# Vision tower, two attention stages: one GpSimd instruction masks the keys of four images, and the second attention's softmax reads its scores from PSUM

## The chip, the cores and the metric

The kernel runs on one core of one Trainium2 chip. The metric is device time in microseconds of one execution; three timed runs of the kernel before are shown, and one execution was taken by the hardware profiler. Engines are named as in the profile: PE is TensorE (matmuls), PEld its weight loads, DVE is VectorE, ACT is ScalarE, POOL is GpSimd, SP is SyncE.

## The reference

The computation is a small vision tower on 128 images: a convolutional tokenizer, then a causal attention with rotary positions, then a layer with a plain attention and a mixture of eight experts, two for each token. Each image has 26 tokens of 192 numbers, with 12 heads of 16.

```python
h = _L0_tok_ref(x, ...)                                   # convolutions -> 25 tokens of 192
h = concatenate([cls_tok, h])                             # 26 tokens
h = h + _L0_attn_ref(_layernorm(h), ...)                  # first attention
h = h + _L0_ffn_ref(_layernorm(h), ...)                   # second attention and the experts

# first attention
q = q * cos + rotate_half(q) * sin ; k likewise
att = softmax(where(causal, q @ k.T * D ** -0.5, -inf)) ; y = att @ v

# second attention: no rotation, no mask
attn = softmax(q @ k.T * scale) ; o = attn @ v
```

## The kernel before

The program has three parts in order of time: the tokenizer (to about 870 us), the two attentions with their norms (about 900 to 1110 us, and 1185 to 1362 us), and the experts. All is in float32. Every engine has its own instruction list, written out by hand, and waits on semaphores; the order on each engine is the order of the code. There is no planner.

Both attentions are emitted by the same functions `attention(a)`, with a = 0 and a = 1. The 128 images are taken in 8 groups `t` of 16 images (`NITS`), and each group in 4 subgroups `sub` of 4 images, so that an attention has 32 subgroups, numbered n. One subgroup passes through the engines like this:

- POOL, `keys`: builds `kbd`, the block-diagonal keys. A half h holds 6 heads of 16 rows, 96 partitions. For each image the 96x26 keys are repeated in 6 column groups, and a 0/1 table `headmask` keeps in column group g only the rows of head g. One image of one half is 96x156 numbers. `kbd` has two buffers; `keys` of subgroup n waits for `s_mm` (the score matmuls of n-2 are done), and at the first subgroup of a group also for `qk_ready` (all queries and keys of the group are there).
- PE, `scores`: 8 matmuls for 4 images and 2 halves (each shows as two instructions in the profile, line 808), into one of four PSUM banks. Before line 808 it waits for `kbd_ready` and `s_out`.
- DVE, `softmax`: in the first attention the causal mask is added on the way from PSUM to the SBUF tile `P` (line 1299), in the second a plain copy stands there (line 1301). Then the row maximum (line 1303), and the difference (line 1305, a tensor_tensor).
- ACT, `exps` (line 1087), then DVE, `normalise`: sum (line 1311), reciprocal (line 1313), product (line 1315, a tensor_tensor).
- PE transposes P (line 829), ACT copies it out (line 1099), PE multiplies it with block-diagonal values `vbd` (line 841), ACT copies the outputs (lines 1109 and 1111). `vbd` is made on DVE in `values` (line 1321, a tensor_tensor of 104x768 numbers).

Beside this each turn of the loop makes one quarter of the queries and keys of a later group: PE `qk` (line 795), which in the second attention ACT copies out (line 1080); in the first attention there are twice as many matmuls, and DVE rotates them (`rotate`: line 1286 twice, from PSUM, and the sum on line 1289, a tensor_tensor of two SBUF tiles).

The order in one turn is, on PE: transposes of n, scores of n+2, `qk`, outputs of n. On DVE: softmax of n+2, `values` of n+1, normalise of n+2, and in the first attention one `rotate`. The last seven turns of an attention have no `qk` and no `rotate`.

Of the kernel before, what the change touches and what calls it, by code (L numbers as in the profile page):

```python
# [32 lines left out]
ALU = mybir.AluOpType  # L33
AX_X = mybir.AxisListType.X
# [22 lines left out]
NTOK = 26  # L57
# [27 lines left out]
def bc(ap, dim, n):  # L85

    a = ap.unsqueeze(dim)
    shape = list(a.shape)
    shape[dim] = n
    return a.broadcast_to(shape)  # L90
# [69 lines left out]
def vit_tower(nc, A, out):  # L160
# [5 lines left out]
    with ExitStack() as ctx:  # L166
# [8 lines left out]
        headmask = sb("headmask", [96, 6])  # L175
# [51 lines left out]
        qkT = [sb(f"qkT{u}", [96, 4, NTOK, BI], to=att) for u in range(2)]  # L227
# [11 lines left out]
        kbd = [sb(f"kbd{u}", [96, 2, 4, 6 * NTOK], to=small) for u in range(2)]  # L239
# [3 lines left out]
        smax = sb("smax", [128, HEADS], to=small)  # L243
# [130 lines left out]
        s_out = sem("s_out")  # L374
        s_shift = sem("s_shift")
        sm = sem("softmax_stat")
# [173 lines left out]
        @block.gpsimd  # L550
        def _(pool):
            pool.sem_inc(cleared, 1)

            def step(i, k):

                pool.wait_ge(gelu3_done, 3 * (SPS * i + k + 1) + 6)
                pool.wait_ge(conv1_steps, SPS * i + k + 1)
                pool.sem_inc(pool_turn, 1)
                for r in range(GRPR[k % NGRP]):
                    patch(pool, k, r, 1)  # L560

            for k in range(2):
                step(0, k)
            with pool.Fori(0, NSB - 1) as i:
                for k in range(2, SPS + 2):
                    step(i, k)
            for k in range(2, SPS):
                step(NSB - 1, k)


            pool.wait_ge(conv3_mm, len(pairs))
            pool.memset(NT[96:128, :, :, :], 0.0).then_inc(rows_cleared, 1)
            pool.wait_ge(rows_cleared, 1)
            pool.memset(NT[96:97, :, :, :], 1.0)
            pool.memset(ot1[64:65, :, :], 1.0).then_inc(ones_set, 1)
            for a in range(2):
                def keys(t, u, sub):

                    n = 4 * (t + NITS * a) + sub
                    if sub == 0:  # L580
                        pool.wait_ge(qk_ready, 4 * (t + NITS * a + 1))
                    pool.wait_ge(s_mm, n + 1)
                    for h in range(2):
                        for j in range(4):
                            last = pool.tensor_tensor(  # L585
                                kbd[sub % 2][:, h, j, :].rearrange("p (g k) -> p g k", g=6),
                                bc(qkT[u][:, 2 + h, :, 4 * sub + j], 1, 6),
                                bc(headmask[:], 2, NTOK), ALU.mult)
                    last.then_inc(kbd_ready, 1)

                with pool.Fori(0, NITS // 2) as i:
                    for u in range(2):
                        for sub in range(4):
                            keys(2 * i + u, u, sub)


            for k, (s0, m) in enumerate(PARTS):
                for j in range(TOPK):
                    pool.wait_ge(ids_ready, k + j + 1)
                    pool.wait_ge(pos_ready, TOPK * k + j + 1)  # L600
                    for s in range(s0, s0 + m):
                        pool.indirect_dma_start(sorted_x[:], bass.IndirectOffsetOnAxis(ap=pos[:, j, s:s + 1], axis=0),  # L602
                                                XS[:, s, :], None).then_inc(sorted_x_in, 16)
                    if j == 0:
                        pool.wait_ge(sorted_x_in, 16 * (TOPK * s0 + m))
                        pool.tensor_copy(XS[:, s0:s0 + m, E + 1:E + 2], g12[:, 1, s0:s0 + m].unsqueeze(2)).then_inc(ids_ready, 1)

            def scatter(i, v):

                t = 4 * i + v  # L610
                pool.wait_ge(y_ready, t + 1 + 2)
                pool.sem_inc(y_turn, 1)
                if v:
                    pool.wait_ge(y_out, 32 * t)
                pool.sem_inc(y_landed, 1)
                for a in range(2):
                    pool.indirect_dma_start(sums[:], bass.IndirectOffsetOnAxis(ap=dest[v % 4][:, a, 0:1], axis=0),  # L617
                                            yt[v % 2][:, a, :], None, compute_op=ALU.add).then_inc(y_out, 16)

            pool.wait_ge(w_resident, 32 * NEXP)  # L620
            pool.wait_ge(sorted_x_in, 16 * TOPK * NTOK)
            pool.wait_ge(filled, 16 * NEXP)
            pool.wait_ge(x_added, 1)
            pool.wait_ge(tiles_ready, 1)
            pool.wait_ge(sums_set, 32)
            run_tiles(pool, lambda i, v: scatter(i, v - 2) if started(i, v - 2) else None)
# [3 lines left out]
        def _(pe):  # L630
# [155 lines left out]
            def attention(a):  # L786
# [14 lines left out]
                def scores(t, u, sub):  # L801
                    n = 4 * (t + NITS * a) + sub
                    pe.wait_ge(kbd_ready, n + 1)
                    pe.wait_ge(s_out, n + 1)
                    v = sub % 2
                    for j in range(4):
                        for h in range(2):
                            last = pe.matmul(ps[32 * j:32 * j + NTOK, SBANK[sub], h * 156:(h + 1) * 156],  # L808
                                             qkT[u][:, h, :, 4 * sub + j], kbd[v][:, h, j, :],
                                             start=True, stop=True)  # L810
                    last.then_inc(s_mm, 1)
# [65 lines left out]
                for n, (s, m) in enumerate(pairs):  # L877
                    if a or n >= 2:
                        pe.wait_ge(proj_out, len(pairs) * a + n - 1)
                    for t in range(m):  # L880
                        o = ps[:, n % 2, t * E:(t + 1) * E]
                        pe.matmul(o, ot0[:, s + t, :], wp0[a][:], start=True, stop=False)  # L882
                        last = pe.matmul(o, ot1[:, s + t, :], wp1[a][:], start=False, stop=True)  # L883
# [312 lines left out]
        def _(dve):  # L1196
# [16 lines left out]
            for h in range(2):  # L1213
# [3 lines left out]
                last = dve.tensor_copy(dst[:, :, 1], src[:, :, 0])  # L1217
# [63 lines left out]
            def attention(a):  # L1281
# [10 lines left out]
                def softmax(t, sub):  # L1292
                    n = 4 * (t + NITS * a) + sub
                    Pv = P[sub]
                    S = ps[:, SBANK[sub], 0:HEADS * NTOK].rearrange("p (h k) -> p h k", k=NTOK)
                    base = 3 * n
                    dve.wait_ge(s_mm, n + 1 + 2)
                    if a == 0:
                        dve.tensor_tensor(Pv[:], S, bc(causal[:], 1, HEADS), ALU.add).then_inc(s_out, 1)
                    else:  # L1300
                        dve.tensor_copy(Pv[:], S).then_inc(s_out, 1)
                    dve.wait_ge(s_out, n + 1 + 4)
                    dve.tensor_reduce(smax[:], Pv[:], AX_X, ALU.max).then_inc(sm, 1)
                    dve.wait_ge(sm, base + 1)
                    dve.tensor_tensor(Pv[:], Pv[:], bc(smax[:], 2, NTOK), ALU.subtract).then_inc(s_shift, 1)  # L1305

                def normalise(t, sub):
                    n = 4 * (t + NITS * a) + sub
# [323 lines left out]
```

## Time and profile before

| what | value |
|---|---|
| median of 3 runs | 1811.66 us (1810.32 to 1812.03) |
| the profiled execution's own time | 1813.37 us |
| its span on the core | 1811.5 us |
| mean granted TensorE clock | 0.864 |
| PE / DVE / ACT / POOL busy | 78% / 78% / 49% / 39% of the span |

The busy shares are averages over three parts with different limits, so what the change is worth is read from stretches of the two attentions. In the rows below a time at the start of a row is in microseconds from the start of the span. "x16" is a count of instructions. What stands in square brackets is the idle time of the engine just before, and what ended it.

### The profile page before, as it was taken

How to read it: one execution, taken by the hardware profiler on the slowest of the kernel's cores; microseconds unless marked ns; L12 is line 12 of the kernel's file. 1: busy time of each engine (PE TensorE's matmuls, PEld its weight loads, DVE VectorE, ACT ScalarE, POOL GpSimd, SP SyncE). 2: the span in 40 equal slices, each digit the busy share in tenths (PEclk: the TensorE clock that was granted, in tenths of full speed). 3: DMA queues.
4: the chain of work that ended last, by engine and by line, in shares of the span. 5: the costliest groups of instructions: out<-in, count | busy, mean ns of one | idle time of the engine just before them, and what ended most of it. 6: DMA issues, size and time to landing. Idle time of an engine off the chain costs nothing.

```text
span 1811.5 us, 33552 instructions
## 1 busy us (share of the span) xinstructions
PE 1418.5 (78%) x11529; PEld 879.4 (49%) x11529; DVE 1405.7 (78%) x1802; ACT 886.5 (49%) x1757; POOL 714.5 (39%) x1031
## 2 busy tenths in 40 slices
PE   3778888988888888867688988478878308999995
PEld 1333333443333433335545547454458307888884
DVE  2999998999989999982489895647775405888884
ACT  1677786787677778762312221233322104554551
POOL 0222322322232322321368883069980651333333
PEclk9889988797898998887899996699977558999998
DMA  3343433443343443421132230044314332333334
GB/s 113 96 106 105 121 102 92 112 109 105 100 114 101 113 111 104 121 51 25 57 70 51 51 57 1 21 104 71 60 29 177 123 125 47 57 57 58 55 57 83
DMA packets 132435, 149.97 MB, mean 83 GB/s; under 512 B 19991, under 2 KB 117089, under 8 KB 132129
## 3 DMA queue, kind: packets, MB, share of 16 engines
q1 hardware_dynamic: 107777, 115.02, 23.9%
q0 software_dynamic: 24544, 33.41, 10.4%
q8 instruction: 74, 1.21, 0.3%
q14 instruction: 40, 0.33, 0.1%
HBM read 83.85 MB, written 23.66 MB: 59 GB/s over the span
## 4 chain that ended last, share of the span: by engine, by line
DVE 36%; PE 33%; POOL 14%; issue 9%; ACT 4%; DMA 2%; SPq 2%; DVEq 0%; POOLq 0%; ACTq 0%
DVE acc L1240 29%; POOL kbd L585 10%; PE ps L922 5%; PE ps L942 4%; PE ps L650 4%; POOL sorted_x L602 3%; PE ps L926 3%; PE ps L795 2%; PE ps L820 2%; PE ps L943 2%; PE ps L705 1%; PE ps L882 1%; PE ps L883 1%; PE ps L908 1%; DVE rope L1286 1%
## 5 line engine op out<-in xcount | busy, mean ns | idle before, releaser
L1240 DVE SCALAR_TENSOR_TENSOR acc<-g,wdw,acc 128x1936 f32<-128x1936 f32 (+1 forms) x320 | 741.8, 2326 | 35.6 <-ACT acc L973 25.7
L431 POOL DMA_DIRECT2D patches<-g x392 | 217.5, 589 | 605.3 <-ACT g L996 571.6
L585 POOL TENSOR_TENSOR kbd<-qkT,headmask 96x156 f32<-96x156 f32 x512 | 321.5, 665 | 154.8 <-ACTq L1082 90.5
L650 PE MATMUL ps<-xin,w 45*64 45x384 f32 x2880 | 260.1, 514 | 40.5 <-DMA xin<-in_windows_dram 29.7
L669 PE MATMUL ps<-acc,wpw 64*64 64x384 f32 x960 | 134.8, 630 | 125.0 <-ACT acc L981 107.2
L650 PEld LDWEIGHTS ps<-xin,w 45*64 45x64 f32 x2880 | 127.4, 140 | 166.6 <-issue 85.1
L617 POOL DMA_INDIRECT sums<-yt,dest x66 | 105.8, 1603 | 209.5 <-DVE yt L1461 176.6
L968 ACT ACTIVATE g<-ps,sb 128x768 f32<-128x768 f32 x120 | 119.2, 994 | 126.2 <-PE ps L650 125.9
L996 ACT ACTIVATE g<-ps,bpw 128x192 f32<-128x192 f32 x480 | 155.2, 441 | 13.6 <-PE ps L674 12.6
L687 PE MATMUL ps<-patches,w 96*64 96x432 f32 (+1 forms) x608 | 142.0, 537 | 15.3 <-DMA patches<-g 9.2
L669 PEld LDWEIGHTS ps<-acc,wpw 64*64 64x64 f32 x960 | 48.0, 176 | 196.2 <-issue 189.3
L981 ACT ACTIVATE acc<-acc,sbdw 128x768 f32<-128x768 f32 x120 | 103.4, 925 | 71.9 <-DVE acc L1240 62.5
L1087 ACT ACTIVATE P<-P 128x312 f32<-128x312 f32 x64 | 29.7, 463 | 217.9 <-DVE P L1305 217.9
L674 PE MATMUL ps<-g,ident 64*64 64x384 f32 x960 | 128.3, 600 | 0.0
L942 PE MATMUL ps<-w2s,hh 128*128 128x384 f32 x396 | 118.5, 367 | 1.3 <-DVE yt L1458 1.3
L1011 ACT ACTIVATE h<-ps,sb 64x144 f32<-64x144 f32 (+2 forms) x200 | 110.9, 578 | 15.1 <-PE ps L687 12.2
L1172 ACT ACTIVATE hf<-ps,b1e 128x256 f32<-128x256 f32 x198 | 75.9, 483 | 81.6 <-PE ps L926 72.6
L795 PE MATMUL ps<-NT,wa 128*96 (+1 forms) x256 | 110.5, 561 | 3.1 <-DVE rope L1286 3.0
L973 ACT ACTIVATE acc<-g,wdw 128x768 f32<-128x768 f32 x120 | 103.0, 923 | 0.0
L687 PEld LDWEIGHTS ps<-patches,w 96*64 96x64 f32 x608 | 54.4, 150 | 96.1 <-issue 76.6
L943 PE MATMUL ps<-w2s,hl 128*128 128x192 f32 x396 | 99.1, 250 | 0.0
L808 PE MATMUL ps<-kbd,qkT 96*26 96x156 f32 x1024 | 55.6, 334 | 55.3 <-POOL kbd L585 54.9
(146 smaller groups left out, 2246.1 us busy)
## 6 DMA issues: line engine op xcount, KB each, us to landing
xin<-in_windows_dram SPq DMA_DIRECT2D x160, 236.2 KB
patches<-g SPq DMA_DIRECT2D x392, 54.0 KB
patches<-g POOLq DMA_DIRECT2D x392, 54.0 KB, 3.0
vrep<-all_values SPq DMA_DIRECT2D x64, 312.0 KB
W<-in_W_dram SPq DMA_DIRECT2D x16, 576.0 KB, 11.4
xt<-sorted_x SPq DMA_DIRECT2D x33, 194.0 KB, 2.7
all_values<-XS SPq DMA_DIRECT2D x26, 192.0 KB, 2.0
b2e<-in_L_ffn_b_dram SPq DMA_DIRECT2D x33, 96.0 KB, 2.9
```

The costliest lines, as they stand in the source:

```text
L431: eng.dma_start(patches[k % 2][:, h, r, :], g3[k % 2][row0:row0 + C1, r // RH2, :, :]).then_inc((q_loaded if h else p_loaded)[k % 2], 16)
L585: last = pool.tensor_tensor(kbd[sub % 2][:, h, j, :].rearrange("p (g k) -> p g k", g=6), bc(qkT[u][:, 2 + h, :, 4 * sub + j], 1, 6), bc(he ...
L650: last = pe.matmul(rowsof(64 * h, 64, 4 * j + 2 * side, 2), w0[rows, dx, :], xin[k % 2][rows, h, 2 * j:2 * j + 2, dx * BI:dx * BI + ROW], ...
L669: pe.matmul(rowsof(64 * c, 64, 4 * j + 2 * side, 2), wpw[rows, g, :], acc[u][rows, 4 * j + 2 * c:4 * j + 2 * c + 2, :], start=True, stop=F ...
L674: last = pe.matmul(rowsof(64 * c, 64, 4 * j + 2 * side, 2), ident[rows, rows], g0[u][rows, 4 * j + 2 * c:4 * j + 2 * c + 2, :], start=Fals ...
L687: last = pe.matmul(ps[64 * (c // 2):64 * (c // 2) + 64, 6 + c % 2, 0:n * 9 * BI], w1[:, h, :], patches[k % 2][:, h, 3 * c:3 * c + n, :], s ...
L795: last = pe.matmul(ps[0:96, (2 * m + rot if a == 0 else m) % 2, 0:NTOK * BI], w[:, h, 96 * m:96 * m + 96], NT[:, h, :, bass.ds(t * BI, BI) ...
L942: pe.matmul(bank[:, 0:2 * E], hi, w2s[u][:, c].rearrange("p a e -> p (a e)"), start=(c == 0), stop=False)
L943: last = pe.matmul(bank[:, 0:E], lo, w2s[u][:, c, 0, :], start=False, stop=(c == HC - 1))
L968: act.activation(g0[u][:, 4 * j:4 * j + 4], rowsof(0, LANES, 4 * j, 4), ACT.Gelu, bias=sb0[:, 1:2], scale=sb0[:, 0:1]).then_inc(gelu0_done, 1)
L996: last = act.activation(dst, src, ACT.Gelu, bias=bpw[:, k % NGRP, side:side + 1])
L1240: ins = dve.scalar_tensor_tensor(o, src, w, o, ALU.mult, ALU.add)
```

## The change

Three edits. In `keys`, the loop over the four images of a half is replaced by one instruction with one more dimension (image j), so that a subgroup takes 2 instructions of 96x624 numbers where it took 8 of 96x156. In `softmax` of the second attention the copy from PSUM is gone; the maximum and the difference read the PSUM bank, and the result still goes to `P`. In `scores` of the second attention the wait for `s_out` is replaced by one for `s_shift`: the bank may be written again once the difference of the subgroup four earlier has been taken.

```diff
                     for h in range(2):
-                        for j in range(4):
-                            last = pool.tensor_tensor(
-                                kbd[sub % 2][:, h, j, :].rearrange("p (g k) -> p g k", g=6),
-                                bc(qkT[u][:, 2 + h, :, 4 * sub + j], 1, 6),
-                                bc(headmask[:], 2, NTOK), ALU.mult)
+                        keys4 = qkT[u][:, 2 + h, :, 4 * sub:4 * sub + 4].rearrange("p k j -> p j k")
+                        last = pool.tensor_tensor(
+                            kbd[sub % 2][:, h].rearrange("p j (g k) -> p j g k", g=6),
+                            bc(keys4, 2, 6), bc(bc(headmask[:], 1, 4), 3, NTOK), ALU.mult)
                     last.then_inc(kbd_ready, 1)
...
                     pe.wait_ge(kbd_ready, n + 1)
-                    pe.wait_ge(s_out, n + 1)
+                    if a == 0:
+                        pe.wait_ge(s_out, n + 1)
+                    else:
+                        pe.wait_ge(s_shift, n - 3)
...
                     if a == 0:
                         dve.tensor_tensor(Pv[:], S, bc(causal[:], 1, HEADS), ALU.add).then_inc(s_out, 1)
-                    else:
-                        dve.tensor_copy(Pv[:], S).then_inc(s_out, 1)
-                    dve.wait_ge(s_out, n + 1 + 4)
-                    dve.tensor_reduce(smax[:], Pv[:], AX_X, ALU.max).then_inc(sm, 1)
+                        dve.wait_ge(s_out, n + 1 + 4)
+                        S = Pv[:]
+                    dve.tensor_reduce(smax[:], S, AX_X, ALU.max).then_inc(sm, 1)
                     dve.wait_ge(sm, base + 1)
-                    dve.tensor_tensor(Pv[:], Pv[:], bc(smax[:], 2, NTOK), ALU.subtract).then_inc(s_shift, 1)
+                    dve.tensor_tensor(Pv[:], S, bc(smax[:], 2, NTOK), ALU.subtract).then_inc(s_shift, 1)
```

On DVE, one turn late in the second attention, before (what stands in brackets is the semaphore that an instruction waits for; `softmax_stat` is the one between two steps of a softmax on DVE itself):

```order
L1301 COPY P<-ps 128x312 [waits s_mm]
L1302 REGISTER_ALU
L1303 TENSOR_REDUCE smax<-P 128x12 [waits s_out]
L1304 ISA
L1305 TENSOR_TENSOR P<-P,smax 128x312 [waits softmax_stat]
L1321 TENSOR_TENSOR vbd<-vrep,vmask 104x768
L1311 TENSOR_REDUCE ssum<-P 128x12 [waits s_exp]
L1312 REGISTER_ALU
L1313 RECIPROCAL srec<-ssum 128x12 [waits softmax_stat]
L1314 REGISTER_ALU
L1315 TENSOR_TENSOR P<-P,srec 128x312 [waits softmax_stat]
```

The same turn now (the lines of the code are one further down):

```order
L1304 TENSOR_REDUCE smax<-ps 128x12 [waits s_mm]
L1305 ISA
L1306 TENSOR_TENSOR P<-ps,smax 128x312 [waits softmax_stat]
L1322 TENSOR_TENSOR vbd<-vrep,vmask 104x768
L1312 TENSOR_REDUCE ssum<-P 128x12 [waits s_exp]
L1313 REGISTER_ALU
L1314 RECIPROCAL srec<-ssum 128x12 [waits softmax_stat]
L1315 REGISTER_ALU
L1316 TENSOR_TENSOR P<-P,srec 128x312 [waits softmax_stat]
```

The copy and its hand-over are gone, the maximum now waits for the scores itself, and the difference has one operand in PSUM. Nothing changes its place. On POOL, the first subgroups of an attention's loop differ in this way (8 instructions of 156 columns become 2 of 624, with the same waits between the subgroups):

```order
-L585 TENSOR_TENSOR kbd<-qkT,headmask 96x156 x8
+L585 TENSOR_TENSOR kbd<-qkT,headmask 96x624 x2
-L585 TENSOR_TENSOR kbd<-qkT,headmask 96x156 x8
+L585 TENSOR_TENSOR kbd<-qkT,headmask 96x624 x2
-L585 TENSOR_TENSOR kbd<-qkT,headmask 96x156 x8
+L585 TENSOR_TENSOR kbd<-qkT,headmask 96x624 x2
```

## Rows read from the trace of the kernel before

**Rows 1.** The page: the chain that ended last, by line.
```profile
DVE acc L1240 29%; POOL kbd L585 10%; PE ps L922 5%; PE ps L942 4%; PE ps L650 4%; POOL sorted_x L602 3%; PE ps L926 3%; PE ps L795 2%; PE ps L820 2%; PE ps L943 2%; PE ps L705 1%; PE ps L882 1%; PE ps L883 1%; PE ps L908 1%; DVE rope L1286 1%
```
**Rows 2.** The chain in 1185 to 1365 us (second attention): shares, and its longest pieces.
```profile
by line: POOL kbd L585 79.9%; issue 8.6%; PE ps L841 3.2%; PE ps L795 3.1%; PE ps L829 0.9%; PE ps L882 0.9%; PE ps L808 0.7%; PE ps L883 0.7%; PE ps L820 0.6%; ACT PT L1099 0.6%; ACT qkT L1080 0.3%; POOLq L591 0.2%; ACT ot L1109 0.1%; POOL
...
1344.23 7.47 POOL kbd L585 x11
```
**Rows 3.** Waits in 1185 to 1365 us: who waited for whom, total us, times, longest.
```profile
DVE P L1301 <- PE ps L808: 61.6, 29, 33.3
...
PE ps L808 <- POOL kbd L585: 36.0, 29, 3.3
```
**Rows 4.** Timeline of POOL from 1192.0 us: the first key instruction of the second attention.
```profile
1192.34 0.53 POOL L585 TENSOR_TENSOR kbd<-qkT,headmask 96x156 f32<-96x156 f32 x1 [90.46 <-ACTq L1082]
```
**Rows 5.** Timeline, 1255.9 to 1260.3 us: one turn of the second attention.
```profile
1256.09 0.79 PE L808 MATMUL ps<-kbd,qkT 96*26 96x156 f32 x16 [1.40 <-POOL kbd L585]
...
1256.96 0.48 DVE L1301 COPY P<-ps 128x312 f32<-128x312 f32 x1 [1.30 <-PE ps L808]
...
1257.99 0.80 DVE L1305 TENSOR_TENSOR P<-P,smax 128x312 f32<-128x312 f32 x1
...
1258.71 1.28 DVE L1321 TENSOR_TENSOR vbd<-vrep,vmask 104x768 f32<-104x768 f32 x1
...
1259.47 0.54 PE L829 MATMUL ps<-ident,P 128*104 128x128 f32 x3
```
**Rows 6.** Timeline of POOL beside that turn, three narrow windows.
```profile
1257.93 1.24 POOL L585 TENSOR_TENSOR kbd<-qkT,headmask 96x156 f32<-96x156 f32 x2
...
1258.41 1.96 POOL L585 TENSOR_TENSOR kbd<-qkT,headmask 96x156 f32<-96x156 f32 x2
...
1260.33 1.24 POOL L585 TENSOR_TENSOR kbd<-qkT,headmask 96x156 f32<-96x156 f32 x2
```
**Rows 7.** Timeline of POOL, 1086.56 to 1088.4 us, while DVE is idle.
```profile
1086.52 1.94 POOL L585 TENSOR_TENSOR kbd<-qkT,headmask 96x156 f32<-96x156 f32 x4
```
**Rows 8.** POOL's other tensor instructions, by shape: count, busy us, mean ns.
```profile
L606 POOL COPY XS<-g 128x14 f32<-128x14 f32 x1 | 0.2, 208 | 1.5 <-DMA sorted_x<-XS,pos 1.5
L606 POOL COPY XS<-g 128x12 f32<-128x12 f32 x1 | 0.2, 204 | 1.6 <-DMA sorted_x<-XS,pos 1.6
...
L1621 POOL MEMSET const-float32-0.0<- 128x1 f32 x1 | 0.1, 104 | 0.2 <-issue 0.2
```
**Rows 9.** Timeline of DVE from 1354.1 us, after POOL's last key.
```profile
1354.15 0.48 DVE L1305 TENSOR_TENSOR P<-P,smax 128x312 f32<-128x312 f32 x1
1354.56 0.95 DVE L1321 TENSOR_TENSOR vbd<-vrep,vmask 104x768 f32<-104x768 f32 x1
1355.42 0.47 DVE L1311 TENSOR_REDUCE ssum<-P 128x12 f32<-128x312 f32 x1
...
1356.19 0.48 DVE L1315 TENSOR_TENSOR P<-P,srec 128x312 f32<-128x312 f32 x1
1356.59 0.95 DVE L1321 TENSOR_TENSOR vbd<-vrep,vmask 104x768 f32<-104x768 f32 x1
```
**Rows 10.** DVE by shape in 985 to 1082 us (first attention): count, busy us, mean ns, idle before.
```profile
L1321 DVE TENSOR_TENSOR vbd<-vrep,vmask 104x768 f32<-104x768 f32 x16 | 19.8, 1235 | 0.0
L1289 DVE TENSOR_TENSOR qkT<-rope 96x416 f32<-96x416 f32 x16 | 11.3, 708 | 0.6
L1305 DVE TENSOR_TENSOR P<-P,smax 128x312 f32<-128x312 f32 x16 | 10.5, 655 | 0.6
...
L1299 DVE TENSOR_TENSOR P<-ps,causal 128x312 f32<-128x312 f32 x17 | 8.1, 474 | 4.5 <-PE ps L808 4.5
```
**Rows 11.** Timeline of DVE from 1030.1 us, first attention, while POOL is idle.
```profile
1033.28 0.59 DVE L1289 TENSOR_TENSOR qkT<-rope 96x416 f32<-96x416 f32 x1
```
**Rows 12.** One stretch: length, PE, PEld, DVE, ACT, POOL busy us, granted clock, DMA share, GB/s.
```profile
1192.00:1337.00 145.00, 112.76 (x1276) 67.33 (x1278) 110.44 (x195) 47.79 (x137) 144.66 (x233) 0.94 0.38 68
```
**Rows 13.** Waits in 1082 to 1110 us, the first attention's end.
```profile
DVE P L1299 <- PE ps L808: 5.6, 4, 2.8
```

## The prediction

> **What bounds the kernel now.** I read the page first, then the chain and the waits of the two attentions, then single turns. The chain of the page gives the key masking on POOL 10% of the span, second only to the convolution on DVE [rows 1]; the page's busy shares hide that, since POOL is at 39% over all. In 1185 to 1365 us POOL's key instructions alone are 79.9% of the chain [rows 2], PE's score matmuls wait 36.0 us for them, and DVE's copy waits 61.6 us for the scores (33.3 of it once, before the first) [rows 3]. The reader is to see there that the second attention is POOL's: from 1192 to 1337 us POOL is busy 144.66 of 145 us, in 233 instructions [rows 12], which is 145 x 8 / 233 = 4.98 us for a subgroup of 8. The first begins at 1192.34 [rows 4], the last ends at 1344.23 + 7.47 = 1351.70 [rows 2]: 159.4 us for 32 subgroups, again 4.98.
>
> One turn shows what stands behind the bound [rows 5]: from the start of the scores (1256.09) to the end of the transposes (1259.47 + 0.54 = 1260.01) PE works without a gap for **3.92 us**, then waits for POOL.
>
> The first attention is not POOL's in the same way. In 985 to 1082 us DVE waits for the scores only 4.5 us [rows 10]; it is DVE's, with PE close behind. Only its last turns, which have no rotation, wait for POOL: 5.6 us [rows 13].
>
> **What an instruction on POOL costs, and what it costs DVE.** While DVE is idle, four key instructions take 1.94 us with the last 0.52 long, so they start (1.94 - 0.52) / 3 = 0.47 to 0.48 us apart [rows 7]. Beside DVE they are slower, and so is DVE. Alone, the difference on line 1305 takes 0.48 us and the value product on line 1321 0.95 [rows 9]; in the turn of rows 5 they take 0.80 and 1.28. POOL's instructions of 1257.93 and 1258.41 end at 1259.17, 0.24 us later than two undisturbed ones (0.48 + 0.52 = 1.00), and from 1258.41 to 1260.33, again two instructions, 1.92 pass instead of 0.96; the next pair, beside the product on line 1315, is late by 0.24 [rows 6]. So a subgroup costs POOL 8 x 0.48 = 3.84, plus 0.24 beside the difference, 0.72 beside the values and 0.24 beside the product, together 5.04, which is the 4.98 of above.
>
> All three of these DVE instructions read two SBUF tiles, and each side seems to wait until the other's instruction is through: the difference began at 1257.99, 0.06 after a POOL instruction, and was 0.32 late, so that this instruction held it off for 0.38 of its 0.48 us. The Trainium skill says the same (SBUF - State Buffer, "Who interferes with whom"): a VectorE instruction with two SBUF inputs and a GpSimd one that reads SBUF exclude each other for the whole instruction, the second fully blocks. By this rule the longer instructions would also hold DVE off for longer, which speaks against the change; if the two only shared bandwidth, the waits would stay as they are and the gain would be some 13 us larger (below).
>
> **Part 1, eight instructions become two.** The trace has none of 96x624. Of 0.48 us for 156 columns a fixed part f does not grow. Bounds: f = 0 gives 4 x 0.48 = 1.92 us; COPYs of 12 and 14 columns take 204 and 208 ns [rows 8], that is 2 ns a column and f = 0.18, so 0.18 + 4 x 0.30 = 1.38; the MEMSET of one column takes 0.104 [rows 8], so 0.10 + 4 x 0.38 = 1.62; the held-off time of above gives f = 0.10 too. I take 1.45, nearer to the COPY, which reads and writes as this does.
>
> In the second attention the difference no longer reads two SBUF tiles, so the stalls left are 0.72 and 0.24. POOL's subgroup is then 2 x 1.45 + 0.96 = **3.86 us** (3.72 at 1.38, 4.80 at 1.92).
>
> What is late next? PE with its 3.92 [rows 5] is equal to it. DVE needs, in the uncontended turn of rows 9: maximum and difference about 0.51 each, values 1355.42 - 1354.56 = 0.86, sum and reciprocal 0.77, product 0.40: 3.05, plus the waits for POOL. With POOL always at work these are set by its instructions: values, one POOL instruction (during which 0.77 passes, and the product waits 0.6), product, the second (during which maximum and difference pass, 1.02, and values wait 0.35). One turn is 0.86 + 1.36 + 0.42 + 1.36 = 4.0. Three engines near 3.9 to 4.0 and hand-overs between them do not meet exactly; I take **4.05 us** a turn. So 32 x (4.98 - 4.05) = 29.8 us.
>
> The granted clock of 0.94 in 1192 to 1337 us [rows 12] means that (1 - 0.94) x 2 x 145 = 17 us were spent at 1.2 GHz. There a PE turn needs up to twice as long, which POOL's slack of 1.06 us a turn hides in part now. With the slack gone 17 us at half speed cost up to 8.5 us, of which I put 4 on the end: **26 us** are gained in the second attention.
>
> **Part 2, the copy.** 0.48 us on DVE, with its hand-over 0.52 [rows 5], 32 times, 16.6 us. DVE idles 1.30 us before it in this turn, so alone it would be worth nothing beyond the shorter way from scores to exponentials at the very end (0.5). Its real worth is that it keeps DVE (3.05 + 0.95 of waits) level with POOL and PE; with it the DVE turn would be 4.5, and the gain would be 14 us less. Maximum and difference from PSUM I take at what line 1299 needs, which reads the same bank: 474 ns [rows 10], against 478 and 483 now. Nothing is queued behind the new wait on `s_shift` that was not behind the old one, and it looks at a difference four subgroups back, some 12 us old.
>
> **Part 3, the first attention.** Here nothing is removed from DVE, and four of its instructions per turn read two SBUF tiles. Their mean durations beside POOL, against alone: 1235 - 950, 708 - 590 and 655 - 480 ns, together 0.58 us a turn [rows 9 to 11]. This is 0.07 for each of POOL's 8 instructions. Now there are 2, but each can hold DVE off for up to 1.45 - 0.10 = 1.35: between 0 and 2.7 us a turn. Following one turn right after a group's keys come free, in which both subgroups can run: the difference waits 0.6, the values (directly behind it) a whole 1.35, the product 0.6, the sum on line 1289 0.25, 2.8 us for four instructions. In the other turns, with POOL waiting for the scores of n-2, I expect 0.3 to 0.6 for each. With 0.55 on the average it is 1.1 a turn, 0.5 more than now; in the 25 turns with a rotation 12.5 us. Against it stand the waits for POOL that go: 4.5 in 97 us, some 5 over this part, and about 3 of the 5.6 in the last turns [rows 10, 13]. Net: **4 us lost**.
>
> **Sum.** Profiled execution 1813.4 - 26 + 4 = 1791; it lies 1.7 above the median of the runs, so I predict **1790 us**. Between 1.38 and 1.62 for the instruction, and -8 to +12 us for the first attention, it is 1780 to 1802.
>
> **Rivals.**
> - *PE alone bounds, locks cost nothing.* The instruction takes 1.38 or less, turns are 3.92 (33.9 us), the clock costs 3, and the first attention gains the 8 us of waits: 1811.7 - 39 = 1773. For it: PE has no gap in 3.92 us; against it: 0.80 and 1.28 in rows 5. Chance 0.15.
> - *POOL's time goes by columns.* The instruction takes 1.92, the one more dimension costs what the fixed part saves: turn 4.80, gain 5.8, first attention 5 lost: 1811. For it: no row shows a large instruction with two inputs; against it: the COPYs. The Trainium skill (GPSIMD Engine Reference, "Elementwise - side-by-side cycle accounting") has 2.6 cycles an element for two inputs; estimated from that page, 624 x 2.6 / 1.2 GHz = 1.35 us plus a start, and the sum by it would be that of the forecast. Chance 0.12.
> - *Slower: DVE is held off for whole instructions.* This is the rule of the skill carried through. Place: the 25 turns of the first attention, and values and product in the second. If the two POOL instructions always meet a DVE instruction near their start, a turn of the first costs 2.7 - 0.6 = 2.1 more, and the second's is 3.05 + 1.35 + 0.6 = 5.0, no gain: at half of that penalty, 26 us, with no gain beside it, 1838. It decides from about 1.05 us more a turn in the first, if the second gains nothing. Against it: POOL has only 3 us of work in a turn of 6. Chance 0.08.
>
> **How the numbers follow.** Forecast 0.65, rivals 0.15, 0.12 and 0.08. The range 1775 to 1808 takes in most of the first rival and a gain cut to a sixth. A measurement tells 0.2%, 3.6 us, from no change. Faster: forecast, first rival and a part of the second, 0.84; within: most of the second, 0.07; slower 0.09.
>
> **What would show it.** POOL's key instructions at 1.4 to 1.5 us apart, up to 2.3 where values lie between; key masking of the second attention from first to last about 130 us instead of 159.4, with waits spread over PE, DVE and POOL; the difference there at 0.48 everywhere; line 1321 and line 1289 longer than now, by up to 1.3 us, in the first attention, and that attention a few us longer. Wrong would be a POOL instruction above 1.7 us, a first attention longer by over 15 us, or a PE clock that falls for longer than now.

## The result and the profile after

The changed kernel takes 1787.44 us (median of 4 runs, 1782.14 to 1792.02) against 1811.85 us: ratio 0.9847, 95% interval 0.9819 to 0.9876. Run once more on another occasion it gave 0.9882 (0.9851 to 0.9914). 1790 was forecast. That the sum came out so near is in part luck: it holds two errors of opposite sign, which the stages show.

Busy time of each engine in the stages of the two kernels. Columns: stretch, its length, PE, PEld, DVE, ACT, POOL busy us (instructions), granted clock, DMA share, GB/s. First the kernel before: the first attention from the first key instruction to the projection, the norms between, the second attention, the rest.

```profile
915.00:1112.30 197.30, 170.49 (x1596) 100.21 (x1594) 172.12 (x308) 41.95 (x128) 162.19 (x256) 0.90 0.25 45
1112.30:1192.30 80.00, 54.87 (x279) 50.14 (x280) 40.58 (x173) 20.03 (x35) 0.00 (x0) 0.77 0.13 38
1192.30:1362.10 169.80, 132.09 (x1486) 82.37 (x1484) 126.40 (x224) 53.90 (x157) 159.34 (x256) 0.88 0.33 58
1362.10:1811.00 448.90, 344.75 (x2213) 297.26 (x2213) 283.19 (x660) 162.19 (x351) 161.08 (x120) 0.85 0.37 85
```

The same stages of the changed kernel, and at last the middle of its second attention:

```profile
911.00:1119.50 208.50, 174.57 (x1596) 101.62 (x1594) 194.73 (x308) 41.33 (x128) 113.88 (x64) 0.88 0.24 42
1119.50:1198.50 79.00, 53.74 (x279) 48.50 (x280) 40.57 (x173) 19.71 (x35) 0.00 (x0) 0.79 0.13 39
1198.50:1336.70 138.20, 130.20 (x1486) 82.39 (x1484) 124.40 (x192) 52.78 (x157) 119.52 (x64) 0.88 0.40 71
1336.70:1781.00 444.30, 339.47 (x2213) 292.38 (x2213) 284.83 (x660) 161.97 (x351) 160.18 (x120) 0.85 0.36 85
...
1216.00:1312.00 96.00, 94.33 (x1135) 58.13 (x1132) 93.25 (x144) 39.91 (x120) 90.57 (x48) 0.99 0.44 80
```

The second attention is **31.6 us shorter** (169.8 to 138.2), the first **11.2 us longer** (197.3 to 208.5). The forecast had 26 us gained and 4 lost, together 22; measured are 31.6 and 11.2, together 20.4. The remaining 10 us between the two spans lie in stages that the change does not touch: the start to the first key is 4 us shorter, the norms between 1, the experts 4.6. Over the 13 traces of this study the start takes 907 to 922 us and the experts' part 444 to 453, without any edit there. So an execution's total is uncertain by more than a stage of it, and below I read stages. Each comes from one traced execution; in second traces of the same kernels the first attention came out within 1.5 us and the second within 2.8.

One turn of the second attention after, DVE's part, then POOL's beside it; these answer to [rows 5, 6]. Columns: start us, length us, engine, line, operation.

```profile
1248.09 1.08 DVE L1316 TENSOR_TENSOR P<-P,srec 128x312 f32<-128x312 f32 x1
1249.09 0.47 DVE L1304 TENSOR_REDUCE smax<-ps 128x12 f32<-128x312 f32 x1
1249.59 0.48 DVE L1306 TENSOR_TENSOR P<-ps,smax 128x312 f32<-128x312 f32 x1
1249.99 1.41 DVE L1322 TENSOR_TENSOR vbd<-vrep,vmask 104x768 f32<-104x768 f32 x1
1251.32 0.46 DVE L1312 TENSOR_REDUCE ssum<-P 128x12 f32<-128x312 f32 x1
1251.82 0.23 DVE L1314 RECIPROCAL srec<-ssum 128x12 f32<-128x12 f32 x1
1252.08 1.08 DVE L1316 TENSOR_TENSOR P<-P,srec 128x312 f32<-128x312 f32 x1
...
1250.55 2.27 POOL L585 TENSOR_TENSOR kbd<-qkT,headmask 96x624 f32<-96x624 f32 x1
```

From product to product 3.99 us pass, and DVE does not pause. The maximum of the turn no longer waits for the scores, as the copy did in [rows 5]. The difference, now with one SBUF input, has its undisturbed 0.48. The value product takes 1.41 and the product 1.08, against 0.95 and 0.48 alone [rows 9]; the POOL instruction beside the values takes 2.27. Over the whole of the second attention, 1195 to 1337 us, their means are (count, busy us, mean ns, idle before):

```profile
L1322 DVE TENSOR_TENSOR vbd<-vrep,vmask 104x768 f32<-104x768 f32 x32 | 44.8, 1401 | 0.0
L1316 DVE TENSOR_TENSOR P<-P,srec 128x312 f32<-128x312 f32 x32 | 34.1, 1067 | 1.1
```

The first attention right after a group's keys come free, DVE, then the first of POOL's instructions there:

```profile
1037.81 0.47 DVE L1301 TENSOR_TENSOR P<-ps,causal 128x312 f32<-128x312 f32 x1
1038.32 0.48 DVE L1304 TENSOR_REDUCE smax<-P 128x12 f32<-128x312 f32 x1
1038.83 1.11 DVE L1306 TENSOR_TENSOR P<-P,smax 128x312 f32<-128x312 f32 x1
1039.86 2.30 DVE L1322 TENSOR_TENSOR vbd<-vrep,vmask 104x768 f32<-104x768 f32 x1
...
1042.84 1.05 DVE L1316 TENSOR_TENSOR P<-P,srec 128x312 f32<-128x312 f32 x1
...
1044.92 0.82 DVE L1291 TENSOR_TENSOR qkT<-rope 96x416 f32<-96x416 f32 x1
1045.67 0.47 DVE L1301 TENSOR_TENSOR P<-ps,causal 128x312 f32<-128x312 f32 x1
...
1038.05 1.55 POOL L585 TENSOR_TENSOR kbd<-qkT,headmask 96x624 f32<-96x624 f32 x1 [9.36 <-DVE qkT L1291]
...
1039.56 1.79 POOL L585 TENSOR_TENSOR kbd<-qkT,headmask 96x624 f32<-96x624 f32 x1
```

Two things are to be seen. POOL's instructions start 1.51 us apart (1038.05, 1039.56) where nothing on DVE holds them up: a large key instruction costs 1.51 us, against 0.48 for a quarter of it [rows 7]; a straight line through both is 0.14 us and 2.2 ns a column. And DVE's turn takes 7.86 us (1037.81 to 1045.67), in which difference, values, product and rotation's sum are late by 0.63, 1.35, 0.57 and 0.23 against their times alone [rows 9, 11].

### The profile page after: what moved, and what is told of

The parts are those of the page before. It is cut to its first block, busy times and chain, and to the rows that moved or that the text cites. A ratio compares the mean times of both kernels' runs of the same rounds, so it can differ in the third digit from the quotient of the medians.

```text
span 1781.2 us, 33118 instructions
## 1 busy us (share of the span) xinstructions
PE 1399.6 (79%) x11529; PEld 869.0 (49%) x11529; DVE 1427.7 (80%) x1770; ACT 883.8 (50%) x1757; POOL 624.8 (35%) x647
## 4 chain that ended last, share of the span: by engine, by line
DVE 41%; PE 35%; issue 12%; POOL 4%; ACT 3%; DMA 2%; SPq 2%; DVEq 0%; POOLq 0%; ACTq 0%
DVE acc L1242 29%; PE ps L924 5%; PE ps L944 4%; PE ps L649 3%; POOL sorted_x L601 3%; PE ps L928 3%; PE ps L794 2%; DVE vbd L1322 2%; PE ps L822 2%; PE ps L945 2%; PE ps L704 2%; DVE smax L1304 1%; PE ps L668 1%; DVE ssum L1312 1%; DVE rope L1288 1%
## 5 line engine op out<-in xcount | busy, mean ns | idle before, releaser
L1242 DVE SCALAR_TENSOR_TENSOR acc<-g,wdw,acc 128x1936 f32<-128x1936 f32 (+1 forms) x320 | 741.6, 2326 | 30.4 <-ACT acc L975 20.5
L585 POOL TENSOR_TENSOR kbd<-qkT,headmask 96x624 f32<-96x624 f32 x128 | 233.4, 1855 | 221.4 <-ACTq L1084 101.2
L649 PE MATMUL ps<-xin,w 45*64 45x384 f32 x2880 | 252.2, 502 | 42.5 <-DMA xin<-in_windows_dram 31.1
L616 POOL DMA_INDIRECT sums<-yt,dest x66 | 104.8, 1588 | 209.9 <-DVE yt L1462 177.0
L686 PE MATMUL ps<-patches,w 96*64 96x432 f32 (+1 forms) x608 | 133.5, 511 | 15.4 <-DMA patches<-g 9.3
L794 PE MATMUL ps<-NT,wa 128*96 (+1 forms) x256 | 110.9, 562 | 22.6 <-DVE rope L1288 22.5
L843 PEld LDWEIGHTS ps<-PT,vbd 104*64 104x64 f32 x1536 | 78.2, 154 | 45.6 <-issue 34.0
L1322 DVE TENSOR_TENSOR vbd<-vrep,vmask 104x768 f32<-104x768 f32 x64 | 96.9, 1514 | 0.0
```

What stands on the lines that cost most here:

```text
L585: last = pool.tensor_tensor(kbd[sub % 2][:, h].rearrange("p j (g k) -> p j g k", g=6), bc(keys4, 2, 6), bc(bc(headmask[:], 1, 4), 3, NTOK) ...
L649: last = pe.matmul(rowsof(64 * h, 64, 4 * j + 2 * side, 2), w0[rows, dx, :], xin[k % 2][rows, h, 2 * j:2 * j + 2, dx * BI:dx * BI + ROW], ...
L686: last = pe.matmul(ps[64 * (c // 2):64 * (c // 2) + 64, 6 + c % 2, 0:n * 9 * BI], w1[:, h, :], patches[k % 2][:, h, 3 * c:3 * c + n, :], s ...
L794: last = pe.matmul(ps[0:96, (2 * m + rot if a == 0 else m) % 2, 0:NTOK * BI], w[:, h, 96 * m:96 * m + 96], NT[:, h, :, bass.ds(t * BI, BI) ...
L1242: ins = dve.scalar_tensor_tensor(o, src, w, o, ALU.mult, ALU.add)
L1322: dve.tensor_tensor(vbd[sub % 2][:], vrep[u][:, 4 * sub:4 * sub + 4, :], bc(vmask[:], 1, 4), ALU.mult).then_inc(v_out, 1)
```

## The experiments

Theory: POOL instructions and DVE instructions with two SBUF inputs exclude each other, each for the whole of the other. From this, POOL's turn in the second attention is its instructions plus what DVE holds up, and DVE's turn is its instructions plus the rest of a POOL instruction at each meeting. Rivals are named with each run.

### The parts alone

`pool_only` takes the edit in `keys` alone, `copy_only` those in `softmax` and `scores` alone; the diffs are the two halves of the change.

> Only the GpSimd part of the change: two instructions a subgroup in both attentions, the second attention keeps its copy from PSUM and its difference of two SBUF tiles. Theory (with the POOL work shortened, DVE and its waits for whole POOL instructions set the second attention's turn): the copy and the contended difference come back on DVE, the turn is 4.5 us or more instead of 3.99, so the second attention keeps some 15 of its 32 us; the first is 11 us longer as in the changed kernel. About 1807 us, range 1800 to 1815. Rival (the copy stood in idle time and POOL's shorter work is the whole gain): the turn stays at 4.0 us and the time at that of the changed kernel, 1787.

> Only the DVE part: maximum and difference of the second attention read PSUM, POOL keeps eight instructions a subgroup. Theory (POOL and DVE exclude each other where the DVE instruction reads two SBUF tiles): the difference no longer holds POOL off for 0.24 us, so POOL's turn falls from 4.98 to 4.75, 32 x 0.24 = 7.7 us gained: about 1803 to 1804. Rival (DVE was idle before the copy, so nothing changes): 1811, within 1.

| | ratio to before, interval | first attention, us | second attention, us |
|---|---|---|---|
| before | 1 | 197.3 | 169.8 |
| pool_only | 1.0027 (1.0005 to 1.0049) | 210.8 | 164.3 |
| copy_only | 0.9996 (0.9972 to 1.002) | 196.8 | 162.5 |
| the change | 0.9847 (0.9819 to 0.9876) | 208.5 | 138.2 |

Each part alone is worth 5 to 7 us of the second attention, both together 31.6. The POOL edit alone made the kernel no faster, rather a little slower. Its time, 1818.59 us, was above the expected range of 1800 to 1815: the second attention kept 5.5 us, not 15, and the kernel before was itself at 1815.30 us on this occasion, 3.5 above the 1811.85 that the range was built on. DVE by shape in `pool_only`, 1210 to 1350 us (count, busy us, mean ns):

```profile
L1320 DVE TENSOR_TENSOR vbd<-vrep,vmask 104x768 f32<-104x768 f32 x28 | 46.9, 1677 | 0.0
L1314 DVE TENSOR_TENSOR P<-P,srec 128x312 f32<-128x312 f32 x28 | 27.8, 994 | 1.0
L1304 DVE TENSOR_TENSOR P<-P,smax 128x312 f32<-128x312 f32 x29 | 21.6, 744 | 1.0
```

The copy puts 0.52 us back on DVE, and the difference, once more of two SBUF tiles, is held off for 0.26 as well; the values are too, by 0.73 where it was 0.45. DVE is busy 149.96 of the 164.3 us, while POOL, the bound before, is down to 116.51:

```profile
1205.40:1369.70 164.30, 135.93 (x1486) 83.51 (x1484) 149.96 (x224) 52.25 (x158) 116.51 (x64) 0.85 0.34 60
```

So the copy did not stand in idle time once POOL was faster: the rival of `pool_only` is out, and the bound had passed to DVE. `copy_only` was expected to give 7.7 us through POOL, and its second attention is 7.3 shorter. POOL's key instructions there, 1184 to 1337 us, are 630 ns on the average, busy 152.0 us where it was 159.4:

```profile
L585 POOL TENSOR_TENSOR kbd<-qkT,headmask 96x156 f32<-96x156 f32 x256 | 152.0, 630 | 90.5 <-ACTq L1085 90.5
```

```profile
1184.40:1346.90 162.50, 130.62 (x1486) 81.93 (x1484) 103.09 (x192) 58.01 (x158) 152.02 (x256) 0.88 0.34 61
```

Whole executions do not show this gain. 7.7 us less would be a ratio of 0.9958, and the interval of 0.9972 to 1.002 leaves it out; 1813.71 us was measured where 1803 to 1804 were expected, as the rival had it (nothing changes). The traced execution was the fastest of the ten, 1796.57 us (the others took 1807.75 to 1819.02), with a start 7.4 us shorter than in the trace of before. So the shorter turn of POOL is shown in this one trace, and why nothing of it reaches the median is open.

### The first attention with eight instructions again

```diff
+                    if a == 0:
+                        ...                        # the old loop, 8 instructions of 96x156
+                    else:
+                        ...                        # 2 instructions of 96x624
```

> The whole change, but the first attention keeps eight key instructions a subgroup; only the second has two. Theory (the first attention is 11 us longer in the changed kernel because DVE waits for whole long POOL instructions): the first attention returns to 197 us from first key to projection, the second keeps its 3.99 us turn: about 1776, range 1771 to 1781. Rival (the first attention is longer for another reason, as the clock): it stays at 208 us and the time at 1787.

> Two key instructions a subgroup in the second attention only. Theory (the first attention's 11 us are real and the rest is as in the changed kernel): ratio 0.006 lower than the changed kernel's beside it. Rival: the same ratio within 0.002, the 11 us of the trace are given back elsewhere.

> The changed kernel once more, beside the two below on the same chip, because its first attention differs by 11 us in the traces and whole executions differ by up to 10 us of themselves. Expected ratio to the kernel before 0.985 to 0.987.

The first attention returned to 196.7 us with the second at 136.7:

```profile
907.60:1104.30 196.70, 169.18 (x1596) 99.88 (x1594) 172.51 (x308) 41.93 (x128) 163.15 (x256) 0.91 0.26 45
1184.50:1321.20 136.70, 128.06 (x1487) 81.15 (x1485) 123.39 (x192) 52.38 (x158) 119.66 (x64) 0.90 0.40 72
```

DVE is busy 172.5 us in the first attention again, where it was 194.7 with the long instructions; its work is the same, the 22 us are longer waits inside its instructions. In whole executions the ratio was 0.9837 (0.9789 to 0.9884) at first, only 0.001 below the change's 0.9847. Beside the changed kernel on the same chip it is 0.9827 (0.9796 to 0.9859) against 0.9882 (0.9851 to 0.9914): 0.0055 lower, near the 0.006 of the theory, though the intervals overlap a little and do not prove it by themselves. The stages of the second traces agree: 209.9 us with the long instructions, 197.3 without. The rival of another cause in the first attention is out by the stage.

### The length of a POOL instruction

`two_images` has four instructions of 96x312 a subgroup in both attentions.

```diff
-                        keys4 = qkT[u][:, 2 + h, :, 4 * sub:4 * sub + 4].rearrange("p k j -> p j k")
+                        for j in (0, 2):
+                            keys2 = qkT[u][:, 2 + h, :, 4 * sub + j:4 * sub + j + 2].rearrange("p k j -> p j k")
...
-                            bc(keys4, 2, 6), bc(bc(headmask[:], 1, 4), 3, NTOK), ALU.mult)
+                                bc(keys2, 2, 6), bc(bc(headmask[:], 1, 2), 3, NTOK), ALU.mult)
```

> The changed kernel, but with two images in a key instruction (96x312, four instructions a subgroup) in both attentions. Theory (DVE's instructions of two SBUF inputs wait for the rest of one POOL instruction, so the wait grows with its length): an instruction costs 0.14 + 2.19 ns x 312 = 0.82 us on POOL, 3.3 a subgroup, plus 0.96 beside DVE: the second attention's turn is 4.2 to 4.3 us instead of 3.99; in the first attention the value product takes some 1.4 us (1.24 with eight, 1.63 with two instructions) and first key to projection takes about 201 us (197 and 208). About 1788 us. Rival (any merging costs the first attention the same, or the length of the instruction plays no part): the value product at 1.24 or 1.63 and the first attention at 197 or 208.

Ratio 0.990 (0.9864 to 0.9937), 1791.07 us; first attention 199.2 us, second 145.6. POOL in 1220 to 1300 us is busy throughout, with 76 instructions in 80 us, 4.21 us for four:

```profile
L586 POOL TENSOR_TENSOR kbd<-qkT,headmask 96x312 f32<-96x312 f32 x76 | 81.6, 1109 | 0.0
```

The theory holds for POOL's turn (4.2 to 4.3 expected) and for the value product (1.43 us, about 1.4 expected, where the rival had 1.24 or 1.63). The length of the first attention decides nothing: 199.2 us lie as near to the rival's 197 as to the 201 expected. DVE in the first attention, 910 to 1095 us:

```profile
L1323 DVE TENSOR_TENSOR vbd<-vrep,vmask 104x768 f32<-104x768 f32 x28 | 40.0, 1429 | 0.0
L1292 DVE TENSOR_TENSOR qkT<-rope 96x416 f32<-96x416 f32 x29 | 22.5, 776 | 1.0
L1307 DVE TENSOR_TENSOR P<-P,smax 128x312 f32<-128x312 f32 x29 | 20.8, 716 | 1.0
L1317 DVE TENSOR_TENSOR P<-P,srec 128x312 f32<-128x312 f32 x29 | 19.2, 662 | 1.0
```

and in the changed kernel, 900 to 1110 us:

```profile
L1322 DVE TENSOR_TENSOR vbd<-vrep,vmask 104x768 f32<-104x768 f32 x30 | 50.1, 1672 | 0.0
L1291 DVE TENSOR_TENSOR qkT<-rope 96x416 f32<-96x416 f32 x32 | 24.6, 770 | 1.1
L1306 DVE TENSOR_TENSOR P<-P,smax 128x312 f32<-128x312 f32 x31 | 24.1, 779 | 1.1
L1316 DVE TENSOR_TENSOR P<-P,srec 128x312 f32<-128x312 f32 x30 | 20.8, 692 | 1.0
```

Against their times alone (0.95, 0.59, 0.48, 0.48) the waits inside the four instructions of a turn are about 0.6 us with instructions of 156 columns [rows 10], 1.1 with 312, and 0.72 + 0.18 + 0.30 + 0.21 = 1.4 with 624. They grow, though there are half and a quarter as many instructions to meet.

### Taking the shared input away

`small_hybrid` goes on from `merge2_only`, with eight key instructions a subgroup in the first attention and two in the second. The first attention adds its mask in place in PSUM, so that maximum and difference read PSUM there too, and the reciprocals of both attentions stand in unused columns of the score bank.

```diff
-                        dve.tensor_tensor(Pv[:], S, bc(causal[:], 1, HEADS), ALU.add).then_inc(s_out, 1)
+                        dve.tensor_tensor(S, S, bc(causal[:], 1, HEADS), ALU.add).then_inc(s_out, 1)
                         dve.wait_ge(s_out, n + 1 + 4)
-                        S = Pv[:]
...
+                    srec = ps[:, SBANK[sub], 336:348]
```

> As merge2_only, and beside it the first attention adds its mask in place in the PSUM bank and takes maximum and difference from there, and the reciprocals of both attentions stand in the score bank in PSUM, so that difference and product read one SBUF tile each; the value product and the rotation's sum still read two. Theory (exclusion goes by two SBUF inputs): difference and product take 0.48 us everywhere, beside POOL too; in the second attention the product falls from 1.07 to 0.48 and the turn from 3.99 to PE's 3.92, 2 us; in the first DVE's turn of 5.9 loses 0.2, 0 to 5 us. About 1772, range 1766 to 1778. Rival (exclusion is of any DVE instruction beside POOL, or the score bank makes PE and DVE wait for each other): the durations stay as they are and the time is that of merge2_only or above.

> With difference and product reading one SBUF tile each, eight key instructions in the first attention. Ratio 0.971, as at first.

It takes 1754.23 us, ratio 0.9713 (0.965 to 0.9777), and 0.9705 (0.9678 to 0.9733) on the second occasion. DVE in 1200 to 1280 us, where POOL is busy 74.94 of 80 us:

```profile
L1313 DVE TENSOR_TENSOR P<-ps,smax 128x312 f32<-128x312 f32 x21 | 10.1, 482 | 0.7
L1324 DVE TENSOR_TENSOR P<-P,ps 128x312 f32<-128x312 f32 x21 | 10.0, 478 | 0.7
...
1200.00:1280.00 80.00, 79.97 (x1002) 50.37 (x1001) 67.77 (x124) 38.81 (x107) 74.94 (x43) 1.00 0.46 82
```

In this attention nothing but the place of the reciprocals differs from `merge2_only`, and the product of the same size fell from 1.07 us, its mean in the changed kernel, to 0.478: the exclusion goes by two SBUF inputs, and the rival of any DVE instruction beside POOL is out. PE is now busy 79.97 of 80 us. Two of its turns follow each other so:

```profile
1242.53 0.78 PE L818 MATMUL ps<-kbd,qkT 96*26 96x156 f32 x16
...
1246.38 0.78 PE L818 MATMUL ps<-kbd,qkT 96*26 96x156 f32 x16
```

PE's own turn is thus 3.85 us at a granted clock of 1.00, not the 3.92 of the prediction, and the changed kernel's 3.99 is not PE's but DVE's, with its waits for POOL. What I underrated is the first attention: 182.3 us instead of 197, 14 us where 0 to 5 were expected.

```profile
907.10:1089.40 182.30, 164.94 (x1597) 98.74 (x1595) 161.77 (x308) 41.99 (x129) 152.25 (x256) 0.92 0.27 49
```

DVE's busy time there fell by 10.7 us (172.51 to 161.77), only a third of a microsecond a turn, and its idle time by 3.7. As DVE set the turn, all of it counted: PE, busy 164.94 of 182.30 us, was not the near second bound I had taken it for.

### Eight instructions with the inputs apart, and two

`small_eight` is the same with eight key instructions in both attentions, `small_psum` with two in both.

> Eight key instructions a subgroup in both attentions, difference and product with one SBUF input each. Theory (POOL's turn is its instructions, 8 x 0.48, plus 0.72 beside the value product and nothing beside the others): the second attention is POOL's again with a turn of 4.56 us instead of 4.98, 13 us less than before there, and 14 us less in the first: about 1786, range 1781 to 1790. Rival (with no contention but for one instruction the eight cost nothing any more): the turn is PE's 3.85 and the time that of small_hybrid, 1754.

> Two key instructions a subgroup in both attentions, with difference and product reading one SBUF tile each as in small_hybrid. Theory: in the first attention only the value product and the rotation's sum can still be held off, but for a whole long instruction: their means rise from 1.20 and 0.63 to about 1.6 and 0.75, and first key to projection from 182 to about 190 us; difference and product stay at 0.48. The second attention as in small_hybrid. About 1762 us, range 1757 to 1768. Rival (the first attention's loss came through difference and product alone): 182 us and 1754.

> The same with two key instructions in both attentions. By the traces the first attention is 4 us shorter (178 against 182): ratio 0.002 lower than the one before it. If the first look was chance: equal within 0.001.

`small_eight`: 1794.12 us, ratio 0.991 (0.9875 to 0.9945), second attention 156.9 us, first 183.5. POOL fills 80 us with 140 instructions, 80 x 8 / 140 = 4.57 us a subgroup against the 4.56 expected:

```profile
L585 POOL TENSOR_TENSOR kbd<-qkT,headmask 96x156 f32<-96x156 f32 x140 | 80.6, 615 | 0.0
1220.00:1300.00 80.00, 68.00 (x830) 42.08 (x830) 55.99 (x106) 32.66 (x89) 80.00 (x140) 1.00 0.36 65
```

Its total is above the range I gave, 1781 to 1790. The second attention is 12.9 us shorter and the first 13.8, as expected (13 and 14); the start took 921.8 us, the longest of all traces, 6.8 more than in the trace of before. That accounts for the traced execution; the ratio of 0.991 is some 16 us, where the two stages have 27.

`small_psum` disproved my expectation, and to the better: 178.0 us in the first attention where 190 were expected, 4 less than with eight instructions. The total is 1756.76 us, ratio 0.971 (0.9679 to 0.9741); on the second occasion, with `small_hybrid` beside it, 0.9654 (0.9624 to 0.9684) against 0.9705 (0.9678 to 0.9733), 0.005 lower where 0.002 was expected, and the first attention takes 177.6 against 183.3 us. DVE in 910 to 1095 us, and the whole stage:

```profile
L1322 DVE TENSOR_TENSOR vbd<-vrep,vmask 104x768 f32<-104x768 f32 x32 | 33.4, 1045 | 0.0
L1291 DVE TENSOR_TENSOR qkT<-rope 96x416 f32<-96x416 f32 x31 | 26.4, 851 | 1.1
...
916.40:1094.40 178.00, 165.81 (x1596) 99.09 (x1594) 163.17 (x308) 41.80 (x129) 118.23 (x64) 0.91 0.27 50
```

The values are late by 0.10 us only and the rotation's sum by 0.26, 0.36 a turn together, not the 0.8 that I had scaled from the changed kernel. DVE is busy 163.17 us, 1.4 more than with eight instructions, and idle 14.8 instead of 20.5: it waits 2.0 us for the scores, where it was 7.1 in `small_hybrid`, since the keys are ready sooner. What the expectation missed is that the loss does not follow from the length of a POOL instruction alone. In the changed kernel the values come directly behind a difference that was itself held off, and so meet a fresh POOL instruction nearly in full (the 2.30 us of 1039.86); here that difference is not held off. That this row of two is the reason is argued from these rows, not shown by a run of its own.

`small_psum` is the fastest kernel of the study, 1750.26 us on the second occasion, 3.5% below the kernel before.

## Why the prediction came out as it did

The path was right: the second attention gains and its bound passes from POOL to DVE, with PE just behind; the first one loses by DVE's waits. Two terms were mis-sized by 5.6 and 7.2 us in opposite directions, and the total is near for that reason.

- **POOL bounds the second attention, and the long instruction is cheap.** Right. 1.45 us were taken, 1.51 measured; the bounds of 1.38 and 1.62 held it. The reason given for going nearer to the COPY was wrong, as a COPY has one input and the key instruction two; the measured fixed part, 0.14 us, lies between the two bounds.
- **The turn of 4.05 us.** Right in size, 3.99, and in mechanism: DVE's values and product wait 0.45 and 0.59 us (1.40 and 1.07 against 0.95 and 0.48), where the walk had 0.35 and 0.6. Wrong in one point: PE was put at 3.92 beside it, and has 3.85 by the run in which it alone bounds.
- **The clock, 4 us lost.** Wrong: no such loss shows. 32 turns of 0.99 us (4.98 to 3.99) are 31.7, the whole of the 31.6 by which the stage is shorter. With the turn's 0.06 this term makes the 5.6 us by which the gain was forecast too small. The stretches at 1.2 GHz did not go: up to the last turns the granted clock is 0.95, some 11 us at that level where it was 17 [rows 12], and 9 of them lie before 1216 us, where it is 0.75. First the middle of the stage before, then the changed kernel's up to its last turns:

```profile
1216.00:1312.00 96.00, 77.18 (x897) 46.60 (x893) 75.18 (x133) 32.14 (x95) 96.00 (x153) 0.96 0.37 67
1198.50:1309.40 110.90, 105.90 (x1210) 63.87 (x1209) 102.32 (x156) 44.15 (x127) 103.23 (x56) 0.95 0.47 84
```

  In the same middle the changed kernel has 0.99, with PE busy 94.33 of 96 us. A busier PE does not by itself explain this, as `small_eight` has 1.00 with PE busy 68.00 of 80. Over the whole stage the clock is 0.88 in both kernels, as the last turns, without `qk`, run mostly at 1.2 GHz in both (0.61 in 1330 to 1362 us before, 0.52 in 1312 to 1336.7 after). Why the slow stretches cost nothing is open.
- **The copy.** Wrong twice. Alone it was said to be worth some 0.5 us, and the second attention in its trace is 7.3 shorter, though the medians of whole executions do not show it: the sum of POOL's turn had the 0.24 us of the difference in it, and I did not carry it into this part. With the POOL edit it was put at 14 us, and without it the second attention is 26 us longer (164.3 against 138.2), since the walk of the turn with a copy left out that the difference is then held off, and holds POOL off, as well.
- **The first attention.** The direction was right, the size wrong: 4 us lost were forecast, 11.2 measured. The term that was mis-sized is the wait of a turn, 1.1 us forecast and 1.4 measured, 0.8 more than before instead of 0.5; and the last seven turns, which wait too, were left out of the 25. DVE's busy time rose by 22.6 us, where 12.5 were put, and its idle time fell by 11.4, where 8 were. The walk of the first turn (2.8 us for four instructions) was met at 2.8; the guess was in the other turns.
- **The rivals.** PE as the only bound did not come, and needs the inputs apart. Time by columns fell with 1.51. The slower case showed its mechanism, DVE held off for whole instructions, at less than half of its price: 1.41 - 0.58 = 0.8 us more a turn of the 2.1, where it decides from 1.05 and no gain in the second. `pool_only`, which has that loss and little gain, came out slower, by 0.27%.

The lock rule of the Trainium skill (SBUF - State Buffer, "Who interferes with whom") was weighed in the prediction with half its force. The traces agree with it: the difference that came 0.78 us after the start of a POOL instruction of 1.51 was late by 0.63 and the values behind it by 1.35, nearly a whole instruction, a product with one SBUF input by nothing. Its advice in the section "Summary: rules for kernel authors", to put the one that may wait off the critical path, is not what helped here; placing an input in PSUM was, since the rule counts inputs in SBUF only.

## What to carry to other kernels

Merging the instructions of an engine that bounds is worth what the engine next in line leaves of it, so count that engine's turn with its waits, not its work alone. When two engines exclude each other, a longer instruction on one can be a longer wait on the other. An edit that takes an instruction out of the exclusion, here by one operand in PSUM, can be worth more than the merging: `small_eight`, with no merging, gained 0.9%, and `pool_only`, with nothing else, gained nothing. Read a gain stage by stage where other stages vary by as much from run to run.

## What the runs showed of the hardware that was not expected

- A POOL tensor_tensor with a further dimension of steps costs little or nothing for it: 0.48 us for 156 columns without it and 1.51 for 624 with it, from start to start, less than four times as much. For 312 the shortest recorded length is 0.85, which includes some overlap with the next.
- An operand's place is worth 0.59 us of a 1.07 us DVE instruction (128x312, reciprocals of 12 columns moved from SBUF to PSUM) while POOL is at work.
- The two edits are worth 5.5 and 7.3 us apart and 31.6 us together in the same stage, in one trace each.
